# A state-space and feed-forward kernel: the output's store moved within the queue of transfers

## What was changed

The output's store now stands behind the two loads of x and ahead of the rows' writes, and it is the store of tile j-5, whose `ot` was made in the iteration before. The pipeline runs one iteration longer at its end (BEHIND is 5). The rows' loads of tile j+2 are now the next thing behind the rows' writes of tile j+2. Waits, sizes and buffers of all transfers are as before.

```diff
-AHEAD, BEHIND = 8, 4
+AHEAD, BEHIND = 8, 5
...
                         sp_.dma_start(xk[32 * g:32 * (g + 1), slot, :], x_t[bass.ds(j.tile(2), 1), :, g, :, :]
                                       .rearrange("n h b c -> (n h) b c")).then_inc(m_xk[slot], 16)
+                if j.on(-5):
+                    sp_.wait_ge(s_ln2, j.count(-5))
+                    slot = j.slot(-5, 2)
+                    for g in range(4):
+                        sp_.dma_start(out_t[bass.ds(j.tile(-5), 1), :, g, :, :].rearrange("n h b c -> (n h) b c"),
+                                      ot[32 * g:32 * (g + 1), slot, :]).then_inc(m_out[slot], 16)
                 if j.on(2):
                     slot = j.slot(2, 2)
                     for i, s_done in ((0, s_sl), (1, s_sx)):
...
-                if j.on(-4):
-                    sp_.wait_ge(s_ln2, j.count(-4))
-                    slot = j.slot(-4, 2)
-                    for g in range(4):
-                        sp_.dma_start(out_t[bass.ds(j.tile(-4), 1), :, g, :, :].rearrange("n h b c -> (n h) b c"),
-                                      ot[32 * g:32 * (g + 1), slot, :]).then_inc(m_out[slot], 16)
```

## The program it belongs to

```python
proj = x @ in_proj_w.T; hs, gate = split(proj)          # 512 channels each
u = silu(conv4(hs) + conv_b)
dt, Bm, Cm = split(u @ x_proj_w.T)                       # 64, 16, 16; each rmsnorm'ed
dt = softplus(dt @ dt_proj_w.T + dt_proj_b)
dA = exp(dt[..., None] * -exp(A_log)); dBu = (dt * u)[..., None] * Bm
h_t = dA_t * h_(t-1) + dBu_t                             # scan over 1024 positions
y = (sum_n h * Cm + u * D) * silu(gate)
x = layernorm(x + y @ out_proj_w.T)
hidden = x @ W1 + b1
q = hidden + phase * w_imag * sin(theta + 0.1 * hidden) * 0.1
out = layernorm(x + relu(q) @ W2 + b2)
```

## Baseline

| what | value |
|---|---|
| median of 3 runs | 2569.18 us (2562.58 to 2571.3) |
| the profiled execution | 2569.76 us, span 2568.0 us |
| PE busy | 2076.4 us (81%) |
| DVE busy | 1883.4 us (73%) |
| ACT busy | 1816.8 us (71%) |
| POOL busy | 2315.9 us (90%) |
| transfers of the core's queue | 131.93 MB, 27.0% of 16 DMA engines |
| granted clock of TensorE | 0.9 |

### Its profile

How to read it: one execution, slowest core, us unless ns; L and a number is a source line. 1 busy time by engine, 2 the same in 40 slices (tenths; PEclk the granted TensorE clock), 3 DMA queues, 4 the chain that set the end, 5 groups by cost and what they waited for, 6 DMA issues and landing times.

```text
span 2568.0 us, 40819 instructions
## 1 busy us (share of the span) xinstructions
PE 2076.4 (81%) x11396; PEld 1305.8 (51%) x11396; DVE 1883.4 (73%) x4722; ACT 1816.8 (71%) x2894; POOL 2315.9 (90%) x2566
## 2 busy tenths in 40 slices
PE   0489888889888888988988888898888889888883
PEld 0345555555555555555555555455555545554442
DVE  2298787778778778777877877787787778778760
ACT  1588777777778777777777777777777777777751
POOL 0757999999999999999999999999999999998877
PEclk9789898899889889988988988998898899889897
DMA  4242322332232233223223322322332232232210
GB/s 100 43 73 38 60 58 42 56 62 45 49 63 54 45 57 60 46 50 62 54 40 62 59 47 51 62 49 45 62 58 43 55 62 45 49 58 53 47 19 9
DMA packets 96304, 134.54 MB, mean 52 GB/s; under 512 B 16781, under 2 KB 92301, under 8 KB 92622
## 3 DMA queue, kind: packets, MB, share of 16 engines
q1 hardware_dynamic: 96078, 131.93, 27.0%
HBM read 71.59 MB, written 58.72 MB: 51 GB/s over the span
## 4 chain that ended last, share of the span: by engine, by line
POOL 36%; issue 23%; DMA 18%; SPq 8%; PE 6%; ACT 4%; DVE 2%; POOLq 1%; ACTq 0%; DVEq 0%
DMA rw<-row_store 17%; POOL kf L963 8%; SPq L305 6%; POOL kr L927 5%; POOL parts L900 5%; POOL rest L887 5%; POOL ot L933 3%; POOL cv L952 3%; PE E L329 3%; POOL parts L894 3%; SPq L280 2%; ACT ll L608 2%; POOL kf L946 1%; ACT parts L610 1%; DVE X L774 1%
## 5 line engine op out<-in xcount | busy, mean ns | idle before, releaser
L774 DVE SCALAR_TENSOR_TENSOR X<-X,bs,ah 128x256 f32<-128x256 f32 (+1 forms) x1728 | 856.1, 532 | 462.5 <-PE X L336 460.4
L531 ACT ACTIVATE dA<-E 128x1024 f32<-128x1024 f32 x512 | 524.2, 1024 | 377.6 <-PE E L329 376.8
L769 DVE TENSOR_TENSOR ah<-X,dA 128x256 f32<-128x256 f32 (+1 forms) x1728 | 743.6, 463 | 16.1 <-PE Y L345 1.3
L329 PE MATMUL E<-rw,selE 96*128 96x512 bf16 x1024 | 334.4, 410 | 307.7 <-DMA rw<-row_store 303.8
L537 ACT ACTIVATE dA<-dA 128x1024 f32<-128x1024 f32 x512 | 526.3, 1056 | 0.0
L946 POOL TENSOR_SCALAR kf<-kf,amp,turn 128x128 f32<-128x128 f32 x512 | 398.2, 794 | 37.0 <-ACT kf L572 37.0
L336 PE MATMUL X<-rw,selX 96*128 96x512 bf16 x1024 | 407.2, 398 | 21.1 <-DVE ah L769 19.7
L980 POOL TENSOR_SCALAR cv<-hs,prm 128x128 f32<-128x128 f32 x1024 | 356.2, 372 | 31.6 <-ACT hs L680 31.0
L353 PEld LDWEIGHTS G<-x1T,wf 128*128 128x128 f32 x2048 | 316.5, 236 | 32.5 <-issue 21.7
L353 PE MATMUL G<-x1T,wf 128*128 128x128 f32 x2048 | 310.2, 317 | 2.3 <-DVE r L832 1.2
L345 PE MATMUL Y<-ah,cz 128*32 128x512 f32 x2048 | 310.8, 706 | 0.4 <-DVE ah L769 0.4
(11 more groups left out here) (142 smaller groups left out, 3520.8 us busy)
## 6 DMA issues: line engine op xcount, KB each, us to landing
row_store<-parts SPq DMA_DIRECT2D x384, 128.0 KB, 2.4
rw<-row_store SPq DMA_DIRECT2D x192, 256.0 KB, 6.5
xn<-in_x SPq DMA_DIRECT2D x256, 32.0 KB
xk<-in_x SPq DMA_DIRECT2D x256, 32.0 KB
out<-ot SPq DMA_DIRECT2D x256, 32.0 KB
wf<-in_w SPq DMA_DIRECT2D x2, 1024.0 KB
rw<-a_parts SPq DMA_DIRECT2D x6, 256.0 KB, 9.6
win<-in_w_in SPq DMA_DIRECT2D x1, 1024.0 KB
```

The costliest lines, as they stand in the source:

```text
L329: last = T.matmul(E[:, I * i:I * (i + 1)], selE[0:ROWS, :], rw[0:ROWS, j.slot(k, 2), strip(t + i), :], start=True, stop=True)
L531: S.activation(pair(j, k, t), E[:, :], ACT.Exp).then_inc(s_p1, 1)
L769: V.tensor_tensor(ah[:, t % ASTEPS, c], X[(t - 1) % 2][:, c], dA[:, step_slot(j, 0, t), c], MUL).then_inc(s_ah, n)
L774: V.scalar_tensor_tensor(X[t % 2][:, c], X[t % 2][:, c], bs[:, j.slot(0, RING), t:t + 1], ah[:, t % ASTEPS, c], MUL, ADD).then_inc(s_h, n)
```

## Measured

Change in run time: +1.7%.

The kernel with the change took 2612.74 us in the median of 4 runs (2611.84 to 2613.64), the kernel before 2569.73 us beside it: a ratio of 1.0173, 95% interval 1.0154 to 1.0192. It is 43 us slower. The forecast was 2458 us.

What follows compares the result with a forecast made beforehand. The loop of each tile was bounded by the rows' round trip and by POOL's own work; both bounds lay near 130 us, of which 110 us was taken, giving 2458 us, 8 times in 10 between 2430 and 2502.

Steps and rivals of the forecast that it cites:

- the store held up the rows' loads: On SP's queue: the output's store delayed the first load of rows to 6.4 us after the parts, without being needed there.
- some 2.0 us a tile sooner: Rows' loads right behind the writes, held only by their landing, some 4.3 us: 64 tiles x 2.0 = 130 us.
- 126.9 us of POOL's idle time in front of the parts: POOL's idle time before its first operation on the parts, about 2 us a tile, bounding what the loop gives back.
- once that is gone POOL's own work sets the tile: After POOL's 126.9 us idle in front of the parts goes, POOL, busy 90% of the span, sets the tile.
- The way to the other side that was named: Stores near x's loads or rows' writes make writes land 3 us later; loop grows 1 us a tile, 2630 us; slower 0.03.

## Afterwards

### Why the prediction was wrong

The forecast was 2458 us, 110 us less than before; measured were 2612.7 us, 43 us more. The main cause of the 43 us: with the rows sooner, TensorE no longer pauses in front of E but in front of the transposes of x1, 4.09 us a tile, and the products behind that pause run at the lower clock, 1.91 us for what takes 1.02. The path from x1 to ACT's sine grows from 10.82 us to 14.18 us in most tiles, and POOL, which sets the tile, waits 2.2 us for the sine where it had waited 1.4 us for the parts. In all eight kernels that were traced the mean tile less POOL's waits is 36.1 to 36.3 us, so what POOL waits is what a tile gains or loses. With the pause filled by six matmuls that nothing uses, the changed kernel took 2522.6 us instead of 2612.7. With two of them, which left a pause of 2.37 us in front of x1's transposes, POOL waited for the sine in none of the 19 tiles where the clock stayed full behind that pause (1.02 us for the same products), and 2.0 us in the mean in the 17 where it fell to half (1.91 us).

Point by point:

- That the store held up the rows' loads was right, and the gain there was larger than forecast: some 2.0 us a tile sooner was the forecast; the first load of rows is issued 3.6 us behind the parts instead of 6.4, 2.8 us sooner. TensorE's wait for rows fell from 303.8 us to 19.8.
- That 126.9 us of POOL's idle time in front of the parts could be had was too much. 46.3 us of it remain after, four waits in the start of the pipeline. In the steady stretch (520 to 2200 us) it was 63.7 us in 45 tiles, 1.4 us a tile and not 2.
- The step that failed is "once that is gone POOL's own work sets the tile". POOL has a second wait in the same tile, for the sine, and it had only 1.3 us in hand: the sine ended at 1246.48 us and POOL came to it at 1247.77. The prediction counted the wait that was there and did not ask which stood next behind it, nor how near.
- What used up the 1.3 us was not in the prediction at all: the products behind the place where TensorE idles can run at the lower clock. The kernel before shows it without any transfer moved. With its pause at the rows partly filled by four such matmuls, TensorE paused 2.87 us at x1; in 20 tiles the clock stayed full behind that pause, the path from x1 to the sine was 10.8 us and POOL did not wait; in 25 tiles, at the same pause, the clock fell, the path was 13.7 us and POOL waited 1.45 us. In the changed kernel, where the pause is 4.09 us, the clock fell in all 44 tiles.
- The way to the other side that was named, the writes landing 3 us later behind the store, did not happen: the writes landed in 2.4 us as before. The 2630 us that it gave lie near the measured time by coincidence.

With its pause filled by six matmuls the changed kernel sends x1 every 36.40 us, 1.2 us sooner than the kernel before (37.57) and close to POOL's own 36.1 to 36.3. In time that is 48 us of the 110 that were forecast. How much of it the store's move alone would give is not shown: the fill also keeps the clock up (0.974 in the mean, 0.90 in the kernel before).

Two things are not settled. With the rows made as late as before and the store left in its new place, the kernel took 2585.6 us: 27 of the 43 us went, and the 15 that stayed were not traced to one cause. And with four matmuls as the fill it took 2565.0 us, more than with two (2540.8) or six: in every other tile TensorE came to the fill only after x1 was there, and POOL waited although the clock was full.

### What to carry to other kernels

When a wait is to be taken off the engine that sets the tile, list all waits of that engine in a steady stretch and also the ones that are just met, with their slack (here 1.3 us in front of the sine). When the first wait is gone, the next one decides what is left of the gain. And when a change lets TensorE run ahead, ask where it will stand idle next: the first products behind that place may run at half the clock, so a pause belongs where nothing waits for them.

### What the runs showed of the hardware that was not expected

Two traces with nearly the same mean clock (0.90 and 0.891) differ by 43 us, and the low stretch lies on the path from x1 to the sine in one and off it in the other; the mean does not show that. Pauses of the same mean length, 2.87 and 2.88 us, were followed by the full clock in 20 tiles and by the half clock in 25 of the kernel before with four matmuls ahead of the rows; in the changed kernel with two matmuls ahead of x1, pauses of 2.37 us were followed by the full clock in 19 tiles and by the half clock in 17. And a small operation of VectorE (lc, 128x128) took 3.1 to 3.5 us in 16 tiles of the changed kernel with four matmuls, against 0.33 to 0.34 us in the tiles between them and 0.71 us in the mean of the kernel before. In the one of 3.19 us, operations of POOL on the parts and on the sine's input ran beside it; whether they are the reason is not shown.
